# Reordered start and first two heads of a mixed-token attention and feed-forward kernel

### Which function is being tuned?

```python
x = x + attn(einsum('bct,bcd->bdt', x, cond_weights[cond]), w_qkv, w_dense)
    # 8 key/value heads, 4 query heads to each, head width 128; causal softmax over 32 tokens
y = einsum('bsi,oi->bso', x, W)                                  # base
y = y + einsum('bsr,or->bso', einsum('bsi,bir->bsr', x, lora_A[label]), lora_B) * 0.5
x = x + einsum('bsi,oi->bso', y, ffn_scale * (q - zero_point)) + bias
```

### What was edited?

The activations x come in two transfers instead of four, and the first head's keys and values in one transfer each; two small loads move behind the others. The first event now covers only the mixed tokens and the first head's keys; the values get an event of their own ("v0"). VectorE takes the magnitudes of x after it has built the blocks for mixing. TensorE mixes all four tiles before the first bound, instead of two before and two after, and gets two runs of matmuls whose results nobody reads: 13 after the picking of the condition weights and 8 after the first bound. The first head's keys are projected by 128 tokens at a time instead of 256, with the bound of "v0" between the second and third. On all engines the second head's step (i = 1) leaves the common loop and gets an order of its own: four query projections, then the first head's `attend`, the second head's values and scores, and only then the first head's dense products. The diff, cut to its core:

```diff
@@ -33,13 +33,13 @@
...
     HL = ((0, 0), (0, 1), (1, 0))
-    WARM = 5
+    WARM, WARM_LONG, WARM_KEYS = 5, 13, 8
     EARLY = range(2, KV - 1)
...
-    x_rows = ext("x_rows", [NT, P, E])
+    x_rows = ext("x_rows", [NT // 2, P, 2, E])
     x_cols = ext("x_cols", [P, NC, TOK])
@@ -109,7 +109,7 @@
-        EVENTS = {"first": (("x", "kv"), NT + 1), "q0": (("q",), 3), "kv1": (("kv",), 2), "q1": (("q",), 3), "d0": (("d",), 3)}
+        EVENTS = {"first": (("x", "k"), NT + 1), "v0": (("v",), 2), "q0": (("q",), 3), "kv1": (("kv",), 2), "q1": (("q",), 3), "d0": (("d",), 3)}
         for j in range(2, KV):
@@ -138,7 +138,7 @@
...
             if i == 0:
-                return ("first", "kv"), ("q0", "q"), ("first", "kv")
+                return ("first", "k"), ("q0", "q"), ("v0", "v")
             if i == 1:
@@ -157,7 +157,7 @@
...
-        names = """num_in wcond_in fsc_in label_in la_in bias_in xt_in out_done
+        names = """k0_in num_in wcond_in fsc_in label_in la_in bias_in xt_in out_done
             warm_ready ones_ready clear_done ident_ready mask_ready pool_turn chain
@@ -168,7 +168,7 @@
...
         s = {n: ctx.enter_context(nc.semaphore(n)) for n in names}
-        x_in = [ctx.enter_context(nc.semaphore(f"x_in{n}")) for n in range(NT)]
+        x_in = [ctx.enter_context(nc.semaphore(f"x_in{n}")) for n in range(NT // 2)]
         rq_in = [[ctx.enter_context(nc.semaphore(f"rq_in{m}{k}")) for k in range(PAIRS)] for m in range(2)]
@@ -254,6 +254,10 @@
...
             def load_head(j, k):
+                if j == 0 and k == 0:
+                    sp.dma_start(RQ[:, 0, 0, :], w_heads[0, 0, :, 0, :]).then_inc(s["k0_in"], 16)
+                    sp.dma_start(RQ[:, 0, 1, :], w_heads[0, 0, :, 1, :]).then_inc(rq_in[0][0], 16)
+                    return
                 if j >= 2:
@@ -269,14 +273,15 @@
...
             sp.dma_start(num[:, :], numbers).then_inc(s["num_in"], 16)
-            sp.dma_start(XN[:, 0, :], x_rows[0, :, :]).then_inc(x_in[0], 16)
-            sp.dma_start(XN[:, 2, :], x_rows[2, :, :]).then_inc(x_in[2], 16)
+            sp.dma_start(XN[:, 0:2, :], x_rows[0, :, :, :]).then_inc(x_in[0], 16)
             for j in range(2):
...
             sp.dma_start(X2[:, :, :], x_cols).then_inc(s["xt_in"], 16)
+            sp.dma_start(fsc[:, :], ffn_affine.to_broadcast([P, 2])).then_inc(s["fsc_in"], 16)
+            sp.dma_start(label[:, :], label_rows).then_inc(s["label_in"], 16)
             for j in range(2, KV):
@@ -337,10 +342,7 @@
...
             act.dma_start(wcond[:, :], w_cond).then_inc(s["wcond_in"], 16)
-            for n in (1, 3):
-                act.dma_start(XN[:, n, :], x_rows[n, :, :]).then_inc(x_in[n], 16)
-            act.dma_start(fsc[:, :], ffn_affine.to_broadcast([P, 2])).then_inc(s["fsc_in"], 16)
-            act.dma_start(label[:, :], label_rows).then_inc(s["label_in"], 16)
+            act.dma_start(XN[:, 2:4, :], x_rows[1, :, :, :]).then_inc(x_in[1], 16)
@@ -409,8 +411,9 @@
...
                 mixed_high(n)
-            act.activation(WQ[0][:, 0, 1, :], RQ[:, 0, 1, :], ACT.Copy, scale=scale["first", "kv"])
-            act.activation(RQ[:, 0, 1, :], RQ[:, 0, 1, :], ACT.Copy, scale=scale["first", "kv"]).then_inc(s["v0_scaled"], 1)
+            act.wait_ge(s["scaled"], event_number("v0") + 1)
+            act.activation(WQ[0][:, 0, 1, :], RQ[:, 0, 1, :], ACT.Copy, scale=scale["v0", "v"])
+            act.activation(RQ[:, 0, 1, :], RQ[:, 0, 1, :], ACT.Copy, scale=scale["v0", "v"]).then_inc(s["v0_scaled"], 1)
             projected(0, KT)
@@ -431,19 +434,27 @@
...
-            STEPS = {1: (1, 1, 0, 0, 1, 3, 3), KV - 1: (1, 1, 1, 1, 2, 3, 3)}
-            for i in range(1, KV):
+            split(1)
+            projected(1, QT + 2)
+            split(1)
+            projected(1, QT + 3)
+            attended(0)
+            split(1)
+            projected(1, VT)
+            exponentials(1)
+            split(3)
+            probabilities_high(1)
+            split(3)
+            STEPS = {KV - 1: (1, 1, 1, 1, 2, 3, 3)}
+            for i in range(2, KV):
                 steps = STEPS.get(i, (1, 1, 1, 1, 1, 3, 2))
...
                     projected(i, QT)
-                if i == 1:
-                    split(steps[0])
-                    projected(i, QT + 2)
                 attended(i - 1)
@@ -619,28 +630,31 @@
...
             dve.wait_ge(s["hot_ready"], 3)
-            for n in range(2):
-                dve.wait_ge(x_in[n], 16)
-                absmax(xrow[:, n:n + 1], XN[:, n, :]).then_inc(s["hot_ready"], 1)
             dve.wait_ge(s["picked"], 1)
...
             absmax(wrow[:, :], picked).then_inc(s["hot_ready"], 1)
-            for n in range(2, NT):
+            dve.wait_ge(s["clear_done"], 1)
+            for n in range(NT // 2):
                 dve.wait_ge(x_in[n], 16)
-                absmax(xrow[:, n:n + 1], XN[:, n, :]).then_inc(s["hot_ready"], 1)
-            dve.wait_ge(s["clear_done"], 1)
-            dve.wait_ge(s["hot_ready"], 4 + NT)
+                absmax(xrow[:, 2 * n:2 * n + 2], XN[:, 2 * n:2 * n + 2, :]).then_inc(s["hot_ready"], 1)
+            dve.wait_ge(s["hot_ready"], 4 + NT // 2)
             dve.tensor_tensor(bmax["first", "x"][:, 0:NT], xrow[:, :], wrow[:, :], ALU.mult).then_inc(s["bmax_done"], 1)
-            pair_max(("w", 0, 0))
+            dve.wait_ge(s["k0_in"], 16)
+            absmax(bmax["first", "k"][:, 0:1], RQ[:, 0, 0, :]).then_inc(s["bmax_done"], 1)
             scales("first")
-            dve.tensor_scalar(WQ[0][:, 0, 0, :], RQ[:, 0, 0, :], scale["first", "kv"], None, ALU.mult).then_inc(s["k0_hi"], 1)
+            dve.tensor_scalar(WQ[0][:, 0, 0, :], RQ[:, 0, 0, :], scale["first", "k"], None, ALU.mult).then_inc(s["k0_hi"], 1)
             dve.wait_ge(s["k0_hi"], 1)
-            low(WQ[0][:, 1, 0, :], RQ[:, 0, 0, :], WQ[0][:, 0, 0, :], "first_lo", scale["first", "kv"])
-            for n in range(NT):
-                mixed_low(n)
+            low(WQ[0][:, 1, 0, :], RQ[:, 0, 0, :], WQ[0][:, 0, 0, :], "first_lo", scale["first", "k"])
+            mixed_low(0)
+            mixed_low(1)
+            dve.wait_ge(rq_in[0][0], 16)
+            absmax(bmax["v0", "v"][:, 0:1], RQ[:, 0, 1, :]).then_inc(s["bmax_done"], 1)
+            mixed_low(2)
+            scales("v0")
+            mixed_low(3)
             pair_max(("w", 0, 1))
@@ -667,22 +681,42 @@
...
             scales("d0")
+            dense_undo(0)
             scores(0)
+            next_max(1)
             projected(1, QT)
...
-            MAXIMA = {1: (0, 1, 0, 2, 1, 1), 2: (1, 1, 1, 1, 1, 1), KV - 3: (1, 1, 1, 0, 1, 2), KV - 2: (1, 1, 1, 1, 1, 1),
+            next_max(1)
+            projected(1, QT + 2)
+            projected(1, QT + 3)
+            attended(0)
+            next_max(1)
+            score_undo(1)
+            projected(1, VT)
+            scores(1)
+            update(0, 0)
+            scales(2)
+            score_undo(2)
+            update(0, 1)
+            probabilities(1)
+            update(0, 2)
+            probabilities_low(1)
+            next_max(1)
+            update(0, 3)
+            next_max(1)
+            MAXIMA = {2: (1, 1, 1, 1, 1, 1), KV - 3: (1, 1, 1, 0, 1, 2), KV - 2: (1, 1, 1, 1, 1, 1),
                       KV - 1: (1, 0, 0, 0, 0, 0)}
...
-            for i in range(1, KV):
+            for i in range(2, KV):
                 maxima = MAXIMA.get(i, (1, 1, 1, 0, 1, 1))
@@ -696,13 +730,9 @@
...
                     dense_undo(i - 1)
-                if i == 1:
-                    projected(i, QT + 2)
                 if last:
...
                 attended(i - 1)
-                if i == 1:
-                    next_max(maxima[1])
                 if i > 1:
@@ -722,12 +752,8 @@
...
                     event(i + 1)
-                if i == 1:
-                    dense_undo(0)
                 next_max(maxima[3])
                 update(i - 1, 0)
-                if i == 1:
-                    score_undo(1)
                 scores(i)
@@ -804,18 +830,20 @@
...
             last.then_inc(s["picked"], 1)
+            for n in range(WARM_LONG):
+                mm(pT[:, :], cold[:, 0:P], cold[:, 0:512], start=True, stop=True)
...
                 pe.wait_ge(s["bd_ready"], n + 1)
-                pe.wait_ge(x_in[n], 16)
+                pe.wait_ge(x_in[n // 2], 16)
                 for c in range(NC):
...
-            maxima_at = {"first": 2, "q0": 4, "kv1": 5, "q1": 7, "d0": 9}
+            maxima_at = {"first": 2, "v0": 3, "q0": 5, "kv1": 6, "q1": 8, "d0": 10}
             for j in range(2, KV):
-                maxima_at[j] = 9 + 5 * (j - 2) + 3
+                maxima_at[j] = 10 + 5 * (j - 2) + 3
                 maxima_at[f"d{j - 1}"] = maxima_at[j] + (4 if j == KV - 1 else 2)
@@ -868,9 +896,11 @@
...
                 pe.wait_ge(s["first_lo"], 1)
-                for n in range(2):
-                    tokens = slice(n * TOK // 2, (n + 1) * TOK // 2)
-                    pe.wait_ge(s["c_lo"], (n + 1) * NT // 2)
```

(27 more changed lines are left out.)

### What does the profiler show before the change?

How to read it: one execution, slowest core, us unless ns; L and a number is a source line. 1 busy time by engine, 2 the same in 40 slices (tenths; PEclk the granted TensorE clock), 3 DMA queues, 4 the chain that set the end, 5 groups by cost and what they waited for, 6 DMA issues and landing times.

```text
span 285.4 us, 5512 instructions; the slowest of 8 cores (281.9 to 285.4 us)
## 1 busy us (share of the span) xinstructions
PE 266.2 (93%) x2287; PEld 147.9 (52%) x2287; DVE 211.8 (74%) x371; ACT 156.8 (55%) x204; POOL 102.0 (36%) x63
## 2 busy tenths in 40 slices
PE   4488998989999999999999999999999999999994
PEld 1476453436444654464446445644464644445782
DVE  0687877998779787878787779788979775653464
ACT  2056576628663766467655765575468699612010
POOL 4011450507150805080517052605171487107200
PEclk9999999999999999999999999999999999999999
DMA  5798543232422332242224221002740000000004
GB/s 131 242 350 312 214 141 97 76 120 77 147 76 74 91 134 74 77 134 88 75 76 153 70 90 59 0 2 74 261 147 2 0 2 0 2 0 2 0 0 147
DMA packets 8808, 27.24 MB, mean 95 GB/s; under 512 B 1488, under 2 KB 1872, under 8 KB 8656
## 3 DMA queue, kind: packets, MB, share of 16 engines
q1 hardware_dynamic: 8064, 26.30, 27.6%
q10 hardware_dynamic: 720, 0.59, 0.7%
HBM read 25.84 MB, written 1.05 MB: 94 GB/s over the span
## 4 chain that ended last, share of the span: by engine, by line
PE 71%; DVE 15%; ACT 6%; DMA 3%; issue 2%; POOL 1%; DVEq 0%; SPq 0%; ACTq 0%
PE pP L864 25%; PE pD L927 23%; PE pP L851 6%; PE pP L887 5%; DMA XN<-x_rows 3%; ACT RQ L379 2%; DVE BM L492 2%; PE pA L987 2%; ACT WQ L377 2%; PE pS L915 2%; DVE QHL L498 2%; DVE AHL L561 2%; PE pS L899 1%; PE pA L812 1%; PE pS L987 1%
## 5 line engine op out<-in xcount | busy, mean ns | idle before, releaser
L864 PE MATMUL pP<-CHL,WQ 128*128 128x512 f16 x468 | 105.0, 379 | 1.6 <-DVE WQ L498 1.0
L927 PE MATMUL pD<-AHL,WD 128*128 128x512 f16 x384 | 85.7, 379 | 1.3 <-issue 0.6
L330 POOL TENSOR_TENSOR WQ<-RQ,WQ 128x1024 f16<-128x1024 f32 (+1 forms) x27 | 56.4, 2099 | 64.0 <-ACT RQ L379 64.0
L864 PEld LDWEIGHTS pP<-CHL,WQ 128*128 128x128 f16 x468 | 44.6, 99 | 52.6 <-DVE WQ L498 1.1
L927 PEld LDWEIGHTS pD<-AHL,WD 128*128 128x128 f16 x384 | 36.9, 99 | 44.6 <-issue 2.5
L330 POOL TENSOR_TENSOR WD<-RD,WD 128x1024 f16<-128x1024 f32 x16 | 34.0, 2130 | 68.5 <-ACT RD L379 68.5
L377 ACT ACTIVATE WQ<-RQ,SC 128x1024 f16<-128x1024 f32 (+1 forms) x27 | 30.3, 1124 | 8.9 <-DVE SC L522 8.9
L492 DVE TENSOR_REDUCE BM<-RQ 128x1 f32<-128x1024 f32 (+1 forms) x29 | 34.3, 1194 | 0.3
L498 DVE SCALAR_TENSOR_TENSOR QHL<-pP,QHL 128x512 f16<-128x512 f32 x32 | 22.0, 689 | 15.0 <-ACT QHL L394 14.7
L568 DVE SCALAR_TENSOR_TENSOR X<-pD,undo,X 128x512 f32<-128x512 f32 x32 | 23.6, 737 | 10.1 <-PE pD L927 10.1
L379 ACT ACTIVATE RQ<-RQ,SC 128x1024 f32<-128x1024 f32 (+1 forms) x27 | 30.2, 1120 | 0.0
(11 more groups left out here) (124 smaller groups left out, 293.9 us busy)
## 6 DMA issues: line engine op xcount, KB each, us to landing
RQ<-w_heads SPq DMA_DIRECT2D x24, 512.0 KB, 4.4
RD<-w_dense SPq DMA_DIRECT2D x16, 512.0 KB, 3.3
X<-x_cols SPq DMA_DIRECT2D x1, 1024.0 KB, 18.5
RQ<-w_base SPq DMA_DIRECT2D x2, 512.0 KB, 6.2
RQ<-q_ffn SPq DMA_DIRECT2D x2, 512.0 KB, 4.1
out<-XN SPq DMA_DIRECT2D x3, 256.0 KB, 2.9
XN<-x_rows ACTq DMA_DIRECT2D x2, 256.0 KB, 9.2
XN<-x_rows SPq DMA_DIRECT2D x2, 256.0 KB, 9.0
```

What stands on the lines that cost most here:

```text
L330: pool.tensor_tensor(part(pair, 1), raw(pair), part(pair, 0), ALU.subtract).then_inc(s["w_lo"], 1)
L864: last = mm(pP[number(i, t) % 2][:, :], head_piece(i, t, w, c), CHL[:, h, c, :], start=(c == 0 and w + h == 0), stop=(c == NC - 1 and w == 1))
L927: last = mm(pD[c % 2][:, :], WD[i % 2][:, w, c, g * P:(g + 1) * P], AHL[:, h, g, :], start=(g == 0 and w + h == 0), stop=(g == G - 1 and w ...
```

### How long did it take before?

| what | value |
|---|---|
| median time of 3 runs | 287.4 us |
| time of the profiled execution | 287.13 us |
| its span, slowest core (core 7) | 285.4 us |
| spans of all cores | 281.9 to 285.4 us |
| mean granted TensorE clock, by core | 0.981 to 1.000 (core 7: 1.000) |
| TensorE matmul busy | 266.2 us (93%) |
| VectorE busy | 211.8 us (74%) |
| ScalarE busy | 156.8 us (55%) |
| GpSimd busy | 102.0 us (36%) |
| chain that ended last: TensorE, VectorE, ScalarE, DMA | 71%, 15%, 6%, 3% |
| magnitude of a weight pair (L492, 128x1024), mean of 29 | 1,194 ns |
| x rows, issue to landing, four transfers of 256 KB | 8.6 to 9.6 us |
| x rows landed, first instruction that reads them | 9.83 us |

### Faster or slower?

The kernel needs nearly the same time, 0.41% less.

The changed kernel takes 286.12 us (median of 20 runs, 285.45 to 288.63) against 287.54 us before (20 runs). The ratio is 0.9959 with a 95% interval of 0.9941 to 0.9977, so the gain is small but lies outside the noise: 1.4 us between the medians. The profiled execution took 285.95 us. One of the 20 executions of the kernel before that belong to the experiments (331.2 us) and the last two experiments ran at a lower granted clock on cores 4 to 7 (0.82 to 0.84 and 0.91 to 0.96), so the first is left out, and those two are read only up to the start of the queries, on cores 0 to 3 unless said otherwise.

The account below looks back on a forecast made before the run. TensorE alone was taken to set the pace in the middle of the run, so earlier wins and losses reach the end. The sum was 287.4 + 1.2 - 2.7 = 285.9 us, range 284.3 to 287.9 us.

Parts of the forecast that it names:

- the start loses 1.2 us: Start: the values wait longer behind the first scales, so value matmuls begin at 22.7 us instead of 21.39.
- the second head's new order wins 2.7: Second head, 45 to 65 us: TensorE's idle time falls from 3.24 us to 0.5, so 2.7 us are won.
- TensorE is never idle in the middle: Middle: TensorE is busy all 30 us from 95 to 125 us, so earlier wins or losses should reach the end.
- 7.2 us from the first scales to the first value matmul: Start: from first scales near 15.5 us, through VectorE's work, ScalarE's passes and GpSimd's, to value matmuls at 22.7 us.
- Its terms for the values: Start: VectorE's work behind the first scales until about 20.0 us, then two ScalarE passes of 0.73 us and GpSimd's 1.16.
- x at about 10 us, first scales near 15.5: Start: with x there at about 10 us, the first bound ends near 14.9 us and first scales come about 0.5 earlier.
- the term for the mixing: Start: the added matmuls give all four mixings the second rate, about 4.6 us.
- 0.5 us of idleness left in the second head: Second head, 45 to 65 us: the new order leaves TensorE an estimated 0.5 us idle, from 3.24.
- The rival in the prediction: Second head: VectorE, busy 18.39 of 20 us, may open as many waits as close; 288.6 us, no chance of its own.

Follow-up runs that it names:

- the last two experiments: The changed kernel without its 13 and 8 added matmuls, 301.64 us; the changed kernel with joint keys and values and x in four transfers, full-clock time not measured.

### Why was the prediction right?

The forecast was 285.9 us and the kernel took 286.12 (before 287.54). Its form was: the start loses 1.2 us, the second head's new order wins 2.7, and since TensorE is never idle in the middle both reach the end. That form is shown. Its sizes were off, the gain by 0.4 us and the loss by 0.3, and these two errors nearly cancel; that the forecast lies within 0.2 us is in part luck.

**The main cause.** The second head's order on the three engines makes the kernel faster. With it alone put into the kernel before, the kernel took 285.16 us, 2.4 us less. The four query projections of that head now stand in a row, then come the first head's weighted values, the second head's values and scores, and only then the first head's dense products. TensorE's wait for the softmax (0.9 us before) and its wait for the attended pieces (0.6 us) are gone, and the stretch from the first query matmul to the bound after this step falls from 47.11 to 44.80 us.

**The start costs about 1 us.** With the rest of the change alone the kernel took 288.43 us, 0.9 us more than before. The prediction named the reason: the values' scale gets a round of its own, behind two mixed tiles, a magnitude and a third tile. It forecast 7.2 us from the first scales to the first value matmul; 7.02 were measured. Before, it was 5.39 on the profiled core but 5.80 in the mean of the cores, since four of them ran the later two mixings slowly as well (3.67 to 3.76 us). In this mean the stretch grew by 1.2 us and the first scales came 0.3 us earlier (13.74 and 13.44 us), a loss of 0.9; the prediction, from the profiled core, had 1.8 and 0.5. (Its terms for the values add up to 22.6 us, not to the 22.7 that stands there.) With the first head's keys and values joined again the stretch is 5.03 us and the kernel takes 284.44 us, 1.7 us less than with the change. The values' own scale round is thus the costliest part of the change.

**The first step that missed: x at about 10 us, first scales near 15.5.** The arrival was read from the one core of the page, which had the latest x of all eight (9.83 us); on the others x was read from 5.41 to 7.75 us. Beside that, the term for the mixing was too large: 4.6 us were forecast at the faster rate, and the four mixings took 3.8 (9.52 to 13.33 us), since the row that the term was sized from, 2.28 us for two mixings on the profiled core before, still held slow matmuls (up to 561 ns, median 275). Without the added matmuls the first half takes 3.76 us instead of 2.02, and the first scales come 2.2 us later (in the mean of cores 0 to 3); so they earn their place. The Trainium skill, "TensorE: Matmul & The Clock Gate", Part 1, describes the array as running at 1.2 GHz until it has been kept busy and at 2.4 GHz then. The trace agrees in the durations of the first two mixings on all eight cores (3.5 to 3.8 us after idleness, 1.95 to 2.02 behind the added matmuls) and, while the slow ones run, in the granted clock on three cores (0.50); the other five show 1.00.

**What the prediction didn't see: the transfers.** Loading x in two pairs instead of four tiles delays the first scales by 0.7 us: with four transfers put back they came at 12.74 us instead of 13.44, and the kernel took 285.42 us, 0.7 us less. It was hidden, since other parts of the new start gave as much back: the first scales came at 13.74 us before. One is the faster mixing. Another is VectorE's order, which no run takes out alone: it now builds the blocks for mixing before it reads x, so the mixing starts 0.1 us after x is first read (8.81 and 8.90 us in the mean), where it was 1.6 us (7.12 and 8.72). The Trainium skill, "DMA: Bandwidth & Descriptors", Rules for kernel authors, advises to coalesce small transfers into a large one; here, with pieces of 512 or 256 KB, the whole megabyte of x did not land earlier in two, and what counts is when the first piece is there.

**The second step that missed: 0.5 us of idleness left in the second head.** 1.06 us remained between 45 and 65 us, in two waits behind the cut of the query pieces (0.6 us) and one of 0.5 us before a dense product, for which the profile names no releaser; so 2.3 us were won there and not 2.7. The rival in the prediction, that VectorE (18.4 of 20 us busy) would open as many waits as it closes, did not come true: it is as busy after (18.13 us) and TensorE waits less. Its load alone did not decide; the order of the work did.

**What was not forecast: the last output.** From VectorE's last addition to the end passed 3.67 us in the mean of the cores before and 4.38 after. The same 1.05 MB leave. The transfers' rate in that stretch, GB/s in 40 slices, and the time from issue to landing (last number), first core 7 before (278 to 286 us) and then core 3 after (276 to 285 us):

```profile
GB/s 0 0 0 0 0 0 0 0 0 0 0 0 0 61 369 358 389 389 358 338 379 318 215 271 369 384 266 282 256 164 67 10 0 0 0 0 0 0 0 0
...
out<-XN SPq DMA_DIRECT2D x3, 256.0 KB, 2.9
```

```profile
GB/s 0 0 0 0 0 0 0 0 0 137 391 355 337 118 109 109 118 109 237 310 355 310 300 205 191 123 155 141 178 137 123 100 14 0 0 0 0 0 0 0
...
out<-XN SPq DMA_DIRECT2D x3, 256.0 KB, 4.2
```

After a good start the second drops to some 110 GB/s for a while. A likely reason is that the cores now end closer together (VectorE's last addition within 1.6 us of each other, before 3.6) and write at once. The other runs fit: where the cores ended within 2.6, 2.4, 1.4 and 1.3 us of each other it took 3.99, 4.14, 4.12 and 4.63 us. The kernel before has the slow stretch too, on core 2, which ended within 0.2 us of three others: 4.84 us. Still it is argued and not shown, as no run here moved only the ends.

Of the 2.3 us won, then, 0.9 went back in the start, and in the mean of the cores 0.7 more in the last output. The slowest core gained more than this mean, 1.3 us of span in the profiled executions, as the kernel before had a core that got its x 2 us after all others. The forecast had neither the last output nor the spread of the cores. It came close because both large terms were sized from the right rows, and because misses nearly cancelled: the gain against the loss, and in the start the mixing against the pairing.

### What carries over to other kernels?

Price each part of a bundle by itself: one reordering was worth 2.4 us here, and two of the parts that came with it, a scale round of its own and paired loads, cost 1.7 and 0.7. Undoing both need not give both back: once x is early, the joint weights can be what comes last. Splitting a shared round so that its first user starts sooner pays only if the second user's chain doesn't then queue behind the first user's work; count the chain to each user. And compare all cores at a few landmarks, since the page's slowest core before and after need not be the same core, nor late for the same reason.

### What did the runs show of the hardware?

- The same float32 mixing of two tiles took 3.76 us after 3.7 us of idleness and 2.02 us right behind a run of matmuls whose results nobody reads, and the granted clock in the record was 1.00 in both on core 3; on core 0 the slow one was recorded as 0.50. So a record of 1.00 did not mean fast matmuls here; the durations of equal matmuls are to be read beside it.
- In the kernel before, x was first read at 5.41 us on one core and at 9.83 on another of the same execution, though both had issued the transfers at the same point of their spans (1.2 and 1.6 us). In the changed kernel the range was 8.01 to 9.65 us.
- The rate of the last output transfers fell to about 110 GB/s in mid-transfer on core 3 of the changed kernel, where it was mostly 250 to 390 GB/s on core 7 of the kernel before; the transfers of 256 KB took 4.2 us to land and not 2.9.
